# One expert FFN moved inside the fourth gated attention, and one turned into chunks of the head attention

### Which function is being tuned?

```python
x = x + attn_a(layernorm(x))   # gated attention in groups of 32: silu projections, squared-relu scores, cumulated k v state
x = x + ffn(layernorm(x))      # 8 experts (128 -> 512 -> 128), top 2 of 8, capacity int(1024 / 8 * 1.25) = 160 per batch
x = x + attn_b(layernorm(x))   # 16 heads of 64, softmax over the query axis, l_w out
x = x + ffn(layernorm(x))      # the same experts again
```

```python
# ffn, per batch
probs = softmax(x @ Wr); p, e = top_k(probs, 2)
pos = cumsum(onehot(e)) - onehot(e); keep = pos < 160
buf[e, b, min(pos, 159)] += x * keep
y = relu(buf @ W1[e] + b1[e]) @ W2[e] + b2[e]
out = sum over the 2 choices of y[e, b, pos] * keep * p
```

### What does the change do?

Batch 0's experts (m = 1) move into the fourth row, between its gate and value projections and its turns of lkT. Batch 1's are m = 2, dense, behind the fourth row. Batch 2's become job 0 of the chunks in the head attention, from step 16; batch 3's become job 1, from step 53; jobs 2 and 3 keep their steps 97 and 161. The forms that began one batch in the tail of another are dropped. Every early scatter and gather waits for its own event of TensorE, one transfer to an event where two had shared one. Adds of gathered answers in the head attention are spread over more steps.

```diff
@@ a_tensor
+            if within is not None:
+                pe.wait_ge(load_f, 96)
+                slots_tensor(pe, within, slots_sb, TR)
+                experts_tensor(pe, within, lambda e: None, (a_vbias, 4 * r + 4), ROW_TURNED)
             pe.wait_ge(a_feat, 3 * r + 1)
...
             pe.wait_ge(a_feat, 3 * r + 3)
+            if within is not None:
+                pe.wait_ge(f_ys, 3 * (within + 1))
@@ a_scalar
+            if within is not None:
+                a.wait_ge(load_f, 96)
+                slots_scalar(a, within, TR)
             for k in range(4):
                 a.wait_ge(a_vbias, 4 * r + k + 1)
...
+            if within is not None:
+                experts_scalar(a, within, lambda e: None, lambda a, m: slots_back_scalar(a, m, ROW_TURNED))
@@ experts_tensor
-            if following is not None:
-                begin_tensor(pe, m + 1, following)
-                pe.wait_ge(f_xs, 3 * (m + 2))
             pe.wait_ge(f_ya, E * (m + 1))
@@ GpSimd
+        def first_scatter(p):
+
+            r = 3
+            beside_row = [(a_sq, 2 * r + 1), (a_sq, 2 * r + 2), (a_sl, 2 * r + 1), (a_sl, 2 * r + 2), (a_kv, 4 * r + 2), (a_kv, 4 * r + 4),
+                          (a_o, 4 * r + 1), (a_o, 4 * r + 2), (lf_tr, 4), (a_o, 4 * r + 3), (a_o, 4 * r + 4), (la_tr, 2 * r + 1),
+                          (f_lg, 3), (a_out, 2 * r + 1), (a_out, 2 * r + 2)]
+            hold(p, f_idx, 2)
+            scatter(p, 1, [0])
+            for c, (s, value) in enumerate(beside_row):
+                hold(p, s, value)
+                scatter(p, 1, [c + 1])
...
+            beside_experts = [(f_h, E * m + 1), (f_h, E * m + 2), (f_h, E * m + 3), (f_h, E * m + 4), (f_y, E * m + 3), (f_y, E * m + 4),
+                              (f_y, E * m + 5), (f_h, E * m + 8), (f_y, E * m + 7), (f_ytr, 3 * m + 3)]
+            beside_row = [(a_lktr, 2 * r + 2), (a_sq, 2 * r + 2), (a_sl, 2 * r + 2), (a_kv, 4 * r + 2), (a_kv, 4 * r + 4)]
...
         def gather(p, step, m, b):
+
+            r = 4
+            beside_row = [(a_o, 4 * r + 1), (a_o, 4 * r + 2), (lf_tr, 6), (a_o, 4 * r + 3), (a_o, 4 * r + 4), (f_lg, 4), (f_str, 3 * m + 6),
+                          (a_out, 2 * r + 1), (a_out, 2 * r + 2)]
+            beside_experts = [(f_h, E * (m + 1) + e) for e in (1, 2, 3, 4, 5, 6)]
@@ chunks of the head attention
+        ROUTE_AT = 13
+        LN_AT = [40, 28, 28]
+        JOBS = [2, 3, 0, 1]
+        JOB_AT = [16, 53, STEPS + 33, 2 * STEPS + 33]
...
+        FIRST_COMBINE = {}
+        for n, g in enumerate((24, 25, 26, 27, 28, 29, 30, 31)):
+            FIRST_COMBINE[g] = (1, n // 4, 2 * (n % 4))
+        for n, g in enumerate((60, 61, 62, 63, 66, 67, 68, 69)):
+            FIRST_COMBINE[g] = (2, n // 4, 2 * (n % 4))
+        COMBINE_AT = [None, 42, 36, 36]
+        NORM_AT = [32, 22, 22]
+        BIAS_AT = [42, 30, 30]
@@ block.tensor
-            a_tensor(pe, 3, 2, 1, slots=1)
-            pe.wait_ge(load_f, 96)
+            a_tensor(pe, 3, 2, 1, within=1, slots=2)
             pe.wait_ge(f_sub, 4)
-            experts_tensor(pe, 1, first_batch_tensor(pe), (a_res, 10), following=slots2)
-            experts_tensor(pe, 2, second_batch_tensor(pe), begun=True, following=slots3)
-            experts_tensor(pe, 3, first_norm_tensor(pe), begun=True)
+            experts_tensor(pe, 2, first_norm_tensor(pe), (a_res, 10))
             c_tensor(pe)
```

More of the change, by code:

```diff
@@ L359, in bass_hybrid @@
         yg = sb("yg", [P, 2, T, P], stack=stage_f)
+        THIRD, LAST_ONE = 3, 4
         POS_A, POS_F = (5, HALF - T * E), (1, 0)
@@ L391, in slots_tensor @@
                 ins.then_inc(f_str, 1)
[L393 to L402, removed]
         def up_tensor(pe, m, e):
@@ L408, in up_tensor, with experts_tensor @@
             ins.then_inc(f_h, 1)
[L410 to L418, removed]
+        def experts_tensor(pe, m, beside, residual=None, turned=TR):
             def up(e):
@@ L428, in down @@
                 pe.wait_ge(f_ha, E * m + e + 1)
-                if e >= 2 or begun:
+                if e >= 2:
                     pe.wait_ge(f_ya, E * m + e - 1)
-                if e == 1 and begun:
-                    pe.wait_ge(f_ys, 3 * m)
                 for c in range(HC):
@@ L436, in down @@
                 ins.then_inc(f_y, 1)
[L438 to L442, removed]
+            pe.wait_ge(f_xs, 3 * m + 2)
+            up(0)
+            pe.wait_ge(f_xs, 3 * (m + 1))
+            up(1)
             for e in range(1, E):
-                if begun and e in (3, 6):
-                    pe.wait_ge(f_xs, 3 * m + e // 3 + 1)
                 if e > 1:
@@ L451, in experts_tensor @@
             beside(E)
-            if following is not None:
-                begin_tensor(pe, m + 1, following)
-                pe.wait_ge(f_xs, 3 * (m + 2))
             pe.wait_ge(f_ya, E * (m + 1))
-            for bk, lo, hi in turned if following is None else TR_AHEAD:
+            for bk, lo, hi in turned:
                 for i in range(lo, hi):
@@ L459, in experts_tensor, with first_norm_tensor @@
                 ins.then_inc(f_ytr, 1)
-        def first_batch_tensor(pe):
+        def first_norm_tensor(pe):
             def beside(e):
@@ L465, in beside @@
                     positions(pe, 3, POS_F)
[L466 to L480, removed]
                 if e == E:
-                    pe.wait_ge(f_ya, E * B - 1)
+                    pe.wait_ge(f_ya, E * (B - 1) - 1)
                     for h in range(2):
@@ L506, in slots_scalar, with slots_back_scalar @@
                 nc.scalar.activation(xsT[:, lo * P:hi * P], bank[:, bk, 0:(hi - lo) * P], ACT.Copy).then_inc(f_xs, 1)
[L508 to L516, removed]
+        def slots_back_scalar(a, m, places):
             for i, (bk, lo, hi) in enumerate(places):
@@ L520, in slots_back_scalar, with experts_scalar @@
                                      ACT.Copy).then_inc(f_ys, 1)
-        def experts_scalar(a, m, beside, kept_st=None, turned=None, begun=False, following=False, prior_st=None):
+        def experts_scalar(a, m, beside, turned=None):
             def hidden(e):
-                if e >= 2 or begun:
+                if e >= 2:
                     a.wait_ge(f_y, E * m + e - 1)
@@ L537, in experts_scalar @@
             hidden(0)
-            if begun:
-                slots_back_scalar(a, m - 1, TR_AHEAD, prior_st)
             for e in range(1, E):
                 hidden(e)
-                if e == E - 1 and following:
-                    slots_ahead_scalar(a, m + 1, range(2))
                 answer(e - 1)
@@ L547, in experts_scalar @@
             beside(E)
-            if following:
-                slots_ahead_scalar(a, m + 1, [2])
-            elif turned:
+            if turned:
                 turned(a, m)
             else:
-                slots_back_scalar(a, m, TR, kept_st)
+                slots_back_scalar(a, m, TR)
         def logits_vector(v, step, m, bk):
@@ new lines, in second_scatter @@
+        def second_scatter(p):
+            m, r = 1, 4
+            beside_experts = [(f_h, E * m + 1), (f_h, E * m + 2), (f_h, E * m + 3), (f_h, E * m + 4), (f_y, E * m + 3), (f_y, E * m + 4),
+                              (f_y, E * m + 5), (f_h, E * m + 8), (f_y, E * m + 7), (f_ytr, 3 * m + 3)]
+            beside_row = [(a_lktr, 2 * r + 2), (a_sq, 2 * r + 2), (a_sl, 2 * r + 2), (a_kv, 4 * r + 2), (a_kv, 4 * r + 4)]
+            hold(p, f_idx, 3)
+            scatter(p, 2, [0])
+            for c, (s, value) in enumerate(beside_experts + beside_row):
+                hold(p, s, value)
+                scatter(p, 2, [c + 1])
@@ L697, in gather @@
             hold(p, f_st, 16 * (m + 1))
+            n = 0
             for q in range(4):
                 for k in range(2):
-                    beside_expert(p, 11 + 2 * q + k)
                     for t in (2 * q, 2 * q + 1):
+                        if n > 0:
+                            hold(p, *(beside_row + beside_experts)[n - 1])
+                        n = n + 1
                         nc.gpsimd.indirect_dma_start(out=yg[:, k, t, :], out_offset=None, in_=yslots[:, :],
@@ L737, in bass_hybrid, with a_tensor @@
         KV_BANK = [6, 6, 7, 7, 4, 4, 5]
-        slots2, slots3 = (buf[:].rearrange("p t c -> p (t c)")[:, 0:SLOTS].rearrange("p (i c) -> p i c", c=P) for buf in (vact, state))
-        def a_tensor(pe, row, route=None, places=None, turn=False, slots=None):
+        ROW_TURNED = [(2, 0, 4), (3, 4, 8), (0, 8, ST)]
+        def a_tensor(pe, row, route=None, places=None, turn=False, within=None, slots=None):
             r = row + 1
@@ L836, in a_tensor, with a_scalar @@
                     ins.then_inc(a_out, 1)
-        def a_scalar(a, row, route=None, turn=False):
+        def a_scalar(a, row, route=None, turn=False, within=None):
             r = row + 1
@@ L991, in rows, with ln_turned @@
             return slice(h * HD, (h + 1) * HD)
-        def chunks_of(b):
-            out = {13: ("xr", 0), 14: ("xr", 1), 15: ("lg", 0), 19: ("pos", 0)}
```

(180 more changed lines are left out.)

14 lines of the change are left out of this document (5 added, 9 removed).

### Where does the old version spend its time?

One profiled execution on the slowest core, in us unless ns is written; L12 is line 12 of the kernel. 1 busy time (PEld: TensorE's weight loads), 2 busy tenths in 40 slices (PEclk: granted clock), 3 DMA queues, 4 the chain that ended last, 5 costly groups with the idle time before them and its releaser, 6 DMA issues.

```text
span 1458.3 us, 43307 instructions
## 1 busy us (share of the span) xinstructions
PE 1424.9 (98%) x18426; PEld 1009.3 (69%) x18426; DVE 1069.0 (73%) x2172; ACT 918.2 (63%) x1727; POOL 280.3 (19%) x325
## 2 busy tenths in 40 slices
PE   7999989999999999999999999999999999999997
PEld 6989954656777665656777756567777566567487
DVE  6885168987666678986666798876667887777764
ACT  5775766666666666666666666666666666666544
POOL 5166713022210022120000121300000213000046
PEclk9999999999999999999999999999999999999999
DMA  8602311011100111010000110110001111100002
GB/s 222 205 19 61 93 49 48 17 29 47 27 14 16 35 29 32 25 44 17 17 16 16 43 33 22 51 31 16 16 16 40 31 25 34 49 16 17 1 20 59
DMA packets 44463, 58.29 MB, mean 40 GB/s; under 512 B 8231, under 2 KB 32656, under 8 KB 44144
## 3 DMA queue, kind: packets, MB, share of 16 engines
q1 hardware_dynamic: 35120, 38.27, 9.6%
q0 software_dynamic: 9152, 17.26, 4.4%
HBM read 22.14 MB, written 19.32 MB: 28 GB/s over the span
## 4 chain that ended last, share of the span: by engine, by line
PE 86%; DVE 6%; issue 3%; POOL 2%; ACT 2%; DMA 1%; POOLq 0%; DVEq 0%; ACTq 0%
PE bank L1134 30%; PE bank L1147 29%; PE bank L1057 6%; PE bank L1062 4%; PE bank L1071 3%; PE bank L1289 2%; PE bank L1285 2%; PE bank L1246 1%; PE bank L434 1%; PE bank L406 1%; DVE stats L1330 1%; PE bank L811 1%; PE bank L815 1%; PE bank L803 1%; DVE nmx L1169 1%
## 5 line engine op out<-in xcount | busy, mean ns | idle before, releaser
L1178 ACT ACTIVATE prob<-bank,nmx 128x1024 f32<-128x1024 f32 x512 | 570.3, 1114 | 419.9 <-DVE nmx L1169 418.5
L1169 DVE TENSOR_REDUCE nmx<-bank 128x1 f32<-128x1024 f32 x512 | 626.4, 1224 | 204.1 <-PE bank L1134 185.1
L1147 PE MATMUL bank<-prob,vsc 64*64 64x512 f32 x4096 | 641.7, 590 | 2.8 <-DVE ctxT L1196 2.0
L1134 PE MATMUL bank<-q,k 64*64 64x512 f32 x2048 | 526.6, 591 | 3.0 <-ACT prob L1178 1.9
L1134 PE MATMUL bank<-q,ks 64*64 64x512 f32 x2048 | 525.2, 590 | 0.0
L1147 PEld LDWEIGHTS bank<-prob,vsc 64*64 64x64 f32 x4096 | 236.3, 133 | 122.4 <-issue 48.1
L1057 PE MATMUL bank<-xT,wqkv_sb 64*64 64x256 f32 (+1 forms) x1560 | 210.5, 435 | 0.0
L1134 PEld LDWEIGHTS bank<-q,ks 64*64 64x64 f32 x2048 | 138.1, 133 | 81.5 <-issue 24.8
L1741 POOL DMA_INDIRECT yg<-yslots,row_ring x64 | 64.9, 1014 | 605.6 <-PE bank L1134 580.2
L1134 PEld LDWEIGHTS bank<-q,k 64*64 64x64 f32 x2048 | 134.2, 133 | 32.6 <-ACT prob L1178 7.4
L1057 PEld LDWEIGHTS bank<-xT,wqkv_sb 64*64 64x64 f32 x1560 | 90.7, 133 | 89.7 <-issue 40.3
(11 more groups left out here) (270 smaller groups left out, 1592.4 us busy)
## 6 DMA issues: line engine op xcount, KB each, us to landing
ks<-k SPq DMA_DIRECT2D x62, 256.0 KB
yslots<-slots_sb SPq DMA_DIRECT2D x7, 640.0 KB, 3.6
slots_sb<-xslots SPq DMA_DIRECT2D x5, 640.0 KB, 4.4
xslots<-xhat_r POOLq DMA_DIRECT2D x5, 512.0 KB, 7.1
yslots<-xhat_r POOLq DMA_DIRECT2D x5, 512.0 KB, 12.3
w_sb<-in_w SPq DMA_DIRECT2D x1, 2048.0 KB, 9.6
wqkv_sb<-in_wqkv SPq DMA_DIRECT2D x1, 2048.0 KB, 19.0
xslots<-xhat_r,row_s POOLq DMA_INDIRECT x112
```

The costliest lines, as they stand in the source:

```text
L1134: ins = nc.tensor.matmul(bank[rows(c), SC[h][n], :], kk[r, cols(2 * j + c, HD)], qst[pi % 2][r, cols(n, HALF)], start=True, stop=True)
L1147: ins = nc.tensor.matmul(bank[rows(h), CX[n], :], vsc[s][rows(r), rows(h)], prob[g % 3][h][rows(r), cols(n, HALF)], start=(j == 0 and firs ...
L1169: nc.vector.tensor_reduce(nmx[:, 2 * s + h:2 * s + h + 1], bank[:, SC[h][0]:SC[h][0] + 2, :], mybir.AxisListType.XY, ALU.max, negate=True) ...
L1178: nc.scalar.activation(prob[g % 3][h][:].rearrange("p (n c) -> p n c", c=HALF), bank[:, SC[h][0]:SC[h][0] + 2, :], ACT.Exp, bias=nmx[:, 2 ...
```

### How long did it take before?

| | |
|---|---|
| time, median of 3 | 1460.08 us (1459.76 to 1460.27) |
| the profiled execution | 1459.99 us, span 1458.3 us, granted clock 1.0 |
| TensorE matmul / weight load | 1424.9 us (98%) / 1009.3 us (69%) |
| VectorE / ScalarE / GpSimd | 1069.0 (73%) / 918.2 (63%) / 280.3 us (19%) |
| chain that ended last | TensorE 86%, VectorE 6%, issue 3% |
| fourth row of the gated attention, first matmul to last | 104.8 to 132.2 us |
| its waits of TensorE for VectorE: qqT, vact | 0.26 us, 0.86 us |
| three dense FFNs | 132.2 to 193.8 us |
| wait of TensorE for the first hidden layer (134.86) | 0.34 us |
| ScalarE: four relus of one expert, one 128x512 copy | 1.25 us, 0.60 us |
| GpSimd: issue of one indirect gather | 1.00 us, 0.30 us between two |
| last gather of batch 0 issued, first add that needs it | 181.89 us, 184.85 us |
| load of 640 KB of slots, issue to landing | 4.4 us |
| in 200:1382, matmuls waited for ctxT, for prob | 2.0 us, 1.9 us |
| weight loads waited for ctxT, in all | 16.6 us |

### What happened to the run time?

New time over old: 1.0092, so slower.

The changed kernel takes 1473.1 us (1472.2 to 1474.7), the kernel before 1460.1: ratio 1.0092, 95% interval 1.0081 to 1.0103. It is slower by 0.9%, a small difference but clear of the interval: 13 us in place of the forecast 3.4. The profiled execution of the changed kernel took 1475.2 us itself, 2 us above the median.

The account below looks back on a forecast made before the run. TensorE, busy 98% of the span, was taken to bound the kernel; about -0.3 us for the moved batch plus edge, load and gather terms was stated to sum to +3.7, with 1463.5 us predicted, range 1459.0 to 1467.5.

Parts of the forecast that it names:

- the chunk form costs only its share of the array: Head attention: a job of 16 ups and 8 downs costs TensorE 19.3 us against 19.6 dense, netting about -0.3 us.
- The price of the array work itself: Head attention steps: 4.30 us without a chunk, 4.83 with an "up", 5.38 with a "down"; 20 transposes keep 2.2 us.
- The late normalized rows: Behind the experts' end: last gather issued 6.8 us ahead instead of 8.6, rows already 0.79 us late; +1.7 us.
- The load of batch 0's slots: Fourth row: load starts from the third row's last event at 101.3, against 109.1 where TensorE wants it; +0.3 us.
- The edges inside the fourth row: Batch 0's experts, nothing beside them: first "up" +0.8, first "down" +0.3, turn back +1.0, scores' banks +1.0, VectorE ahead -1.1.
- the two waits for VectorE that went: Fourth row: VectorE gets ahead of row 3, whose waits of 0.26 and 0.86 us go; -1.1 us.
- the first "down": Batch 0's experts inside the fourth row: it waits for its hidden layer, +0.3 us.
- the expected 1.0 us for the banks of the scores: Fourth row: the quadratic scores wait for three copies that empty banks 2, 3 and 0, +1.0 us.
- The way to the other side: Head attention: spread combining adds and fuller steps remove pair-end waits (16.6 us for ctxT); half real gives about 1456; faster 0.18.

### Why was the prediction wrong?

**Direction right, size wrong.** The forecast was 1463.5 us, with 1467.5 as the upper end; 1473.1 was measured, against 1460.1 before. The main cause of the 13 us is that three pieces of the change put a result of VectorE behind TensorE's need of it: four chunk steps that stand directly behind a routing chunk (7.4 us of the time), the late gathers of batch 0 (5.3 us), and the output bias added late (1.5 us). With all three mended and the exchange of dense work for chunks left as it is, the kernel took 1457.6 us, 15.5 less and 2.7 less than before the change.

**The step that failed first: the chunk form costs only its share of the array.** The forecast priced a job of chunks at 19.3 us against 19.6 dense, from steps that had no neighbour in their way, and put waiting between chunks at nothing. It did not look at which steps the jobs now stand in. Four of them (16 and 20 in the first job, 80 and 84 in the second) come directly behind a chunk with logits or positions, in the one bank that all chunks share, and VectorE frees that bank only behind two score maxima of 1.22 us each. TensorE waited 1.7 us in each, 6.9 in all. With those four steps left without a job chunk the kernel took 1465.7 us in place of 1473.1, 7.4 less, and in the traces the stretch from the first score to the end shrank by 9.0. This is the largest part.

**The price of the array work itself held, and the pair ends paid some of it back.** With the four steps free, a step with an "up" (products with the first layer's weights) takes 4.8 us and one with a "down" (the second layer's) 5.4, against the quiet 4.3, as the forecast had it; with the six steps of transposes the added job of 30 chunks costs 19.7 us, close to the forecast 19.3. Yet the stretch from the first score to the end took only 14.6 us more than before (1274.6 against 1260.0). The difference lies in the steps without a chunk. Where a pair of heads ends they took up to 5.25 us; summed over all of them, the net excess over the quiet step (4.305 us, as 4.30 and 4.31 alternate) was 5.7 us before, over 143 steps, and 1.1 us with the four steps free, over 113. Some of these steps now hold a chunk and take no longer than any other step with such a chunk. Others had adds of gathered answers beside them that now stand elsewhere, which is probably why step 96 fell from 5.25 to 4.71 us with no chunk in either kernel. No run separates the two.

**The late normalized rows: seen, and under-priced.** The forecast saw that the last gather of batch 0 would be issued closer to the end of the experts (6.8 us ahead of it in place of 8.6) and gave that 1.7 us. TensorE's wait for the normalized rows grew from 1.1 to 3.1 us, close to that. But behind the wait the clock was at half level, a cost that the forecast did not have: eight transposes took 2.05 us where the same eight take 1.04, and the ten behind them 2.13 where they take 1.25. The gather itself was held by the sixth expert of batch 1. With the last six gathers held by three experts instead of six the last one was issued 66.9 us behind the first matmul of the fourth row instead of 70.6, wait and half clock were gone, and the kernel took 1467.8 us, 5.3 less.

Of this clock the Trainium skill says, on the page "TensorE: Matmul & The Clock Gate", Part 1, that it has two levels, 1.2 and 2.4 GHz, set by how busy the engine has been of late. The trace agrees: in shares of the higher level the granted clock was 0.50 from 107 to 113 us and 1.00 before the change in the same stretch, the values between (0.94, 0.87, 0.71) are means of stretches in which it changed, and both times it fell behind waits of TensorE.

**Not in the forecast at all: the output bias of the fourth row.** Before the change GpSimd adds this bias between its scatters (the indirect transfers that put tokens into the slots). The change puts GpSimd's addition of 2.4 us behind all sixteen scatters, from 103.67 to 106.05 us. There it meets VectorE choosing experts, operations of 0.22 us on operands in SBUF. One of them, with two inputs there, took 2.78 us and ended with the addition. TensorE waited 1.9 us for the mask and 0.8 for the residual that follows, where it had waited 0 and 0.34. The same move made alone in the kernel before gave a 2.79 us operation, a wait of 1.97 us, and 2.4 us more time. In its old place, 93.67 to 96.03, the addition ran beside VectorE's product of a bank with the gate, which was not held (0.69 us at 95.26).

The Trainium skill has this rule on the page "SBUF — State Buffer", in the section "SBUF: two separate sides": VectorE with two inputs in SBUF and a GpSimd operation that reads SBUF exclude each other, and whichever comes second waits for the whole of the other. The runs agree in both directions: held with two inputs in SBUF (2.78 and 2.79 us in place of 0.22), not held with one input in a bank, which lies in PSUM (0.69 us). Which one came first they do not settle, as VectorE's record begins 0.3 us before that of the addition (103.47 and 103.79).

Putting the bias back in the changed kernel brought the time down by 1.5 us (1473.1 to 1471.6), not the 5 expected. Part of the rest is known. The stretch from the first matmul of the fourth row to batch 0's slots fell from 13.02 to 9.49 us, 3.5 us: the two waits, worth 2.6, went, and with them 2.6 us of half clock, which two of the four profiled executions with these waits have; but the scatters behind the addition came late, and the load of batch 0's slots made TensorE wait 1.42 us. Why the times show 1.5 of these 3.5 us is not settled.

**The load of batch 0's slots: +0.3 forecast.** The forecast's own terms (101.3 + 1.0 + 2.0 + 4.8 = 109.1 us, wanted at 109.1) give 0.0 and not +0.3. Without that term its sum is +3.4, which is the 1463.5 it states; with it +3.7, or 1463.8. In the changed kernel the load caused no wait, as TensorE came late itself. With the bias back among the scatters it caused 1.42 us: from 96.63 us on GpSimd issued them without a break, 1.0 us each and 0.30 between, and the last went out at 104.34 us, not at 101.3.

**The edges inside the fourth row: the sum right, partly by luck.** The forecast gave them +2.0. Batch 0's experts there take 23.1 us where a chained dense FFN takes 19.6, +3.5, and the rest of the row is 1.4 us shorter, 1.1 of it the two waits for VectorE that went: +2.1 net. The parts differ and cancel: the first "down" waited 1.14 us, not 0.3, because ScalarE had four activations of the values (2.19 us) before the hidden layer, while the expected 1.0 us for the banks of the scores did not come.

**The way to the other side: right in kind, about half in size.** The forecast named less waiting at pair ends as what might bring 1456, if half of 16.6 us were real. The steps without a chunk did lose 4.7 us of excess. With the three losses mended the kernel is at 1457.6, so the gain was there, but behind losses that the forecast had not counted.

### What carries over to other kernels?

When work moves into a pipelined stage, its price per unit from quiet steps is the smaller question; list which steps it will now stand next to, and for each shared bank what frees it and where that stands in the other engine's program. An operation that only paces transfers still runs on an engine: before it is put off, look at what runs beside its new place, above all an elementwise GpSimd operation beside short VectorE operations on a critical chain. And a wait of about 3 us on TensorE should be priced with what may follow it at the lower clock.

### What was not expected of the hardware?

- A VectorE operation of 0.22 us was stretched to 2.78 and 2.79 us by one GpSimd addition of 2.38 us, in two different kernels, and ended within 0.1 us of it.
- A wait of 3.1 us was followed by half clock in three of three profiled executions. In the changed kernel the eighteen transposes behind it took 1.8 us longer, from their first start to the start of the projections (3.90 against 2.06), which with the wait makes 4.9 of the 5.3 us gained. The pair of waits of 1.9 and 0.8 us was followed by it in two of four (granted 0.50 from 107 to 113 us in the changed kernel, 2.6 us lost) and by 1.00 in the other two, one of which has the same instructions up to there.
- Each of the four waits of 1.7 us cost more than itself: the steps that hold them took 6.8 to 7.1 us where steps with the same kind of chunk take about 4.8, and the stretch from the first score to the end shrank by 9.0 us when 6.9 us of waits went. Why is not shown.
